# Eight-layer kernel: X read in four transfers, constants made inside the first attention's front

### What is the reference?

```python
def _L0_attn_a_ref(x, Wqkv, bqkv, Wout, bout):
    qkv = (x @ Wqkv + bqkv).reshape(B, L, 3, n_heads, head_dim)
    q, k, v = (qkv[:, :, 0], qkv[:, :, 1], qkv[:, :, 2])
    scores = jnp.einsum('bqhd,bkhd->bhqk', q, k) / math.sqrt(head_dim)
    bias = -jnp.abs(pos[None, :] - pos[:, None])
    scores = scores + slopes[None, :, None, None] * bias[None, None]
    probs = jax.nn.softmax(scores, axis=-1)
    out = jnp.einsum('bhqk,bkhd->bqhd', probs, v).reshape(B, L, D)
    return out @ Wout + bout

x = x + _L0_attn_a_ref(_layernorm(x), ...)   # then seven more layers
```

### What was edited?

X is read in four transfers, one for each sequence, with a semaphore each, and the mean of a sequence waits for its own. The constants are made inside the front of the first attention. GpSimd sets the ones and the value columns, which VectorE did before, and counts the distances. ScalarE converts the distance table before its first squares. VectorE makes the slopes and the bias rows between normalising the first sequence and its first bias add. SyncE stores the bias rows after the weights are in, the rows of ones first, and the wait for them stands before the first load of operands.

```diff
@@ norm_and_project
+        const, read = start or (None, None)
+        if start:
+            const.scratch(kk)
...
             def mean(s):
                 c = cut[s]
+                if start:
+                    dve.wait_ge(read[s], 16)
                 link(dve.tensor_reduce(neg_mean[:, c], X[:, c, :], AX, ALU.add))
...
             mean(0)
             mean(1)
             normalise_step(0)
+            if start:
+                const.make(dve, ident)
             dve.wait_ge(weights_in, 1)
             for s in range(BATCH):
                 take(s, 0)
...
+            if start:
+                const.take(act)
             spread(0)
             spread(1)
             keep_turned(0)
...
         def _(pool):
+            if start:
+                const.count(pool)
             for x in range(BATCH * UNITS):
...
             fetch(sp)
             sp.sem_inc(weights_in, 1)
+            if start:
+                const.keep(sp)
             for s in range(BATCH):
...
                         sp.wait_ge(stored[b], 16 * 3)
+                    if start:
+                        const.wait(sp)
                     operands.load(sp, 0, 0)
@@ class Constants
     def count(self, pool):
         half = SEQ // 2
+        pool.memset(self.rows[:, 3, :], 1.0).then_inc(self.ones_made, 1)
         away = self.away[:, :].bitcast(I32)
...
+        pool.memset(self.v_cols[:], 0.0).then_inc(self.cleared, 1)
+        pool.wait_ge(self.cleared, 1)
+        pool.memset(self.v_cols[:, :, :, :, HD:HD + 1], 1.0)
...
-    def make(self, dve, ident, ident_ready):
+    def make(self, dve, ident):
...
         link(last)
-        link(dve.memset(self.rows[:, 3, :], 1.0))
-        link(dve.memset(self.v_cols[:], 0.0))
-        link(dve.memset(self.v_cols[:, :, :, :, HD:HD + 1], 1.0))
-        dve.wait_ge(ident_ready, 2)
...
     def keep(self, sp):
+        sp.wait_ge(self.ones_made, 1)
+        for row in (0, 1, 2, 6, 7, 8):
+            sp.dma_start(self.bias_dram[row], self.rows[:, 3, :]).then_inc(self.kept, 16)
         sp.wait_ge(self.made, self.steps)
         sp.dma_start(self.bias_dram[3:6].rearrange("r h t -> h r t"), self.rows[:, 0:3, :]).then_inc(self.kept, 16)
-        for row in (0, 1, 2, 6, 7, 8):
-            sp.dma_start(self.bias_dram[row], self.rows[:, 3, :]).then_inc(self.kept, 16)
+
+    def wait(self, sp):
         sp.wait_ge(self.kept, 16 * 7)
@@ build
-        read = k.sem("x_read")
+        read = [k.sem(f"x_read{s}") for s in range(BATCH)]
...
-        with ExitStack() as inner, nc.Block() as block:
-            const.scratch(Kit(nc, inner))
-
-            @block.vector
-            def _(dve):
-                const.make(dve, ident, ident_set)
-
-            @block.scalar
-            def _(act):
-                const.take(act)
-
+        with nc.Block() as block:
             @block.sync
             def _(sp):
-                sp.dma_start(X[:, :, :], x_dram).then_inc(read, 16)
-                const.keep(sp)
-                sp.wait_ge(read, 16)
+                for s in range(BATCH):
+                    at = slice(s * TPB, (s + 1) * TPB)
+                    sp.dma_start(X[:, at, :], x_dram[:, at, :]).then_inc(read[s], 16)
...
-                const.count(pool)
```

More of the change, by code:

```diff
@@ L176, in norm_and_project @@
 def norm_and_project(nc, tag, X, w, V, parts_dram, scale, head_of, ident, safe, wide, operands, fetch,
-                     damp=None, prepare=None):
+                     damp=None, prepare=None, start=None):
     VERS = 1 if damp is None else 2
@@ L1254, in __init__ @@
         self.kept = k.sem("const_kept")
+        self.ones_made = k.sem("const_ones_made")
+        self.cleared = k.sem("const_cleared")
     def scratch(self, k):
@@ L1295, in keep, with attention_layer @@
     def keep(self, sp):
+        sp.wait_ge(self.ones_made, 1)
+        for row in (0, 1, 2, 6, 7, 8):
+            sp.dma_start(self.bias_dram[row], self.rows[:, 3, :]).then_inc(self.kept, 16)
         sp.wait_ge(self.made, self.steps)
         sp.dma_start(self.bias_dram[3:6].rearrange("r h t -> h r t"), self.rows[:, 0:3, :]).then_inc(self.kept, 16)
-        for row in (0, 1, 2, 6, 7, 8):
-            sp.dma_start(self.bias_dram[row], self.rows[:, 3, :]).then_inc(self.kept, 16)
+    def wait(self, sp):
         sp.wait_ge(self.kept, 16 * 7)
-def attention_layer(nc, tag, X, w, ident, operands, head_of, fetch, attend_all, safe, damp=None, prepare=None):
+def attention_layer(nc, tag, X, w, ident, operands, head_of, fetch, attend_all, safe, damp=None, prepare=None,
+                    start=None):
     with ExitStack() as stack:
@@ L1310, in attention_layer @@
         norm_and_project(nc, f"{tag}_qkv", X, w, V, operands.parts_dram, 1.0 / math.sqrt(HD), head_of, ident, safe,
-                         wide, operands, fetch, damp, prepare)
+                         wide, operands, fetch, damp, prepare, start=start)
         joined = k.sb(f"{tag}_joined", [P, TOK])
@@ L1330, in alibi_span, with alibi_attention @@
     return max(0, J * P - reach), min(SEQ, (J + 1) * P + reach)
-def alibi_attention(nc, tag, X, w, ident, parts_dram, const, head_of, fetch):
+def alibi_attention(nc, tag, X, w, ident, parts_dram, const, head_of, fetch, read):
     with ExitStack() as stack:
@@ L1353, in attend_all @@
             choose(nc, wide, direct, general)
-        attention_layer(nc, tag, X, w, ident, operands, head_of, fetch, attend_all, SAFE_BAND_SCORE)
+        attention_layer(nc, tag, X, w, ident, operands, head_of, fetch, attend_all, SAFE_BAND_SCORE,
+                        start=(const, read))
 def decay_attention(nc, tag, X, w, ident, parts_dram, const, head_of, fetch):
@@ L2792, in build @@
         parts, head = parts_dram, head_of[:, :]
-        todo = [("a", lambda w, fetch: alibi_attention(nc, "a", X, w, idn, parts, const, head, fetch)),
+        todo = [("a", lambda w, fetch: alibi_attention(nc, "a", X, w, idn, parts, const, head, fetch, read)),
                 ("m0", lambda w, fetch: moe_ffn(nc, "m0", X, w, idn, fetch)),
```

### What does the profiler show before the change?

The page is one execution under the profiler, slowest core; times in us unless marked ns, Lnnn a source line. Parts: engine busy times, 40 slices in busy tenths (PEclk is TensorE's granted clock), DMA queues, the critical chain, the costliest instruction groups (busy, mean ns, idle before and its releaser), DMA issues. The chain is left out here.

```text
span 3343.8 us, 52758 instructions
## 1 busy us (share of the span) xinstructions
PE 2896.5 (87%) x17952; PEld 1297.1 (39%) x17952; DVE 2164.3 (65%) x3644; ACT 2375.2 (71%) x3492; POOL 210.8 (6%) x177
## 2 busy tenths in 40 slices
PE   4788888899999578888989999969979756999996
PEld 2221221566776311111147666732237541111115
DVE  6677777677776767767767777769999861000004
ACT  5789789555444679999955554456635657999994
POOL 2000000100000310000010000010000010000002
PEclk8899899999999789999999999989989867999998
DMA  5445443000000444435300000000000014232320
GB/s 121 66 59 68 64 67 49 26 0 0 0 0 1 121 95 62 64 53 69 52 31 0 0 0 0 1 27 1 1 1 0 0 30 95 41 54 47 57 49 28
DMA packets 76709, 125.45 MB, mean 38 GB/s; under 512 B 12936, under 2 KB 28200, under 8 KB 75628
## 3 DMA queue, kind: packets, MB, share of 16 engines
q1 hardware_dynamic: 76492, 122.65, 21.6%
HBM read 87.49 MB, written 29.16 MB: 35 GB/s over the span
## 5 line engine op out<-in xcount | busy, mean ns | idle before, releaser
L1815 ACT ACTIVATE m_mix_hidden<-m_mix_up_ps 128x512 f32<-128x512 f32 x512 | 305.6, 597 | 294.2 <-PE m_mix_up_ps L1750 294.2
L1072 ACT ACTIVATE b_direct_probs<-b_direct_s_ps 128x1024 f32<-128x1024 f32 x512 | 473.7, 1094 | 19.2 <-PE b_direct_o_ps L984 12.0
L1758 PE MATMUL m_mix_down_ps<-m_w,m_mix_hidden 128*128 128x128 f32 x4096 | 474.8, 276 | 0.0
L1072 ACT ACTIVATE c_att_probs<-c_att_s_ps 128x1024 f32<-128x1024 f32 x512 | 470.2, 1220 | 4.4 <-PE c_att_o_ps L984 3.2
L1758 PEld LDWEIGHTS m_mix_down_ps<-m_w,m_mix_hidden 128*128 128x128 f32 x4096 | 467.2, 192 | 15.3 <-issue 15.3
L1072 ACT ACTIVATE a_direct_probs<-a_direct_s_ps 128x1024 f32<-128x1024 f32 (+10 forms) x512 | 432.1, 938 | 57.0 <-DVE a_direct_s_ps L1109 43.3
L1750 PE MATMUL m_mix_up_ps<-m_mix_ZT,m_w 128*128 128x512 f32 x1024 | 471.0, 618 | 0.0
L1109 DVE SCALAR_TENSOR_TENSOR a_direct_s_ps<-distance,slopes,a_direct_s_ps 128x512 f32<-128x512 f32 (+3 forms) x512 | 355.4, 732 | 116.5 <-PE a_direct_s_ps L964 105.1
L1106 DVE TENSOR_TENSOR b_direct_s_ps<-b_direct_s_ps,distance 128x512 f32<-128x512 f32 x512 | 335.9, 695 | 142.9 <-PE b_direct_s_ps L964 142.1
L1095 DVE COPY c_att_taken<-c_att_o_ps 128x512 f32<-128x512 f32 x32 | 22.1, 692 | 453.4 <-PE c_att_o_ps L984 453.4
L984 PE MATMUL b_direct_o_ps<-b_direct_probs,v_cols 128*32 128x512 f32 x2048 | 276.1, 612 | 14.2 <-DVE b_direct_taken L1095 13.2
(11 more groups left out here) (368 smaller groups left out, 3339.6 us busy)
## 6 DMA issues: line engine op xcount, KB each, us to landing
qk_parts<-b_qkv_parts SPq DMA_DIRECT2D x48, 256.0 KB, 3.3
qk_parts<-a_qkv_parts SPq DMA_DIRECT2D x24, 256.0 KB, 3.5
a_k_rows<-qk_parts SPq DMA_DIRECT2D x32, 192.0 KB
a_q_rows<-qk_parts SPq DMA_DIRECT2D x32, 192.0 KB
b_k_rows<-qk_parts SPq DMA_DIRECT2D x32, 192.0 KB
b_q_rows<-qk_parts SPq DMA_DIRECT2D x32, 192.0 KB
qk_parts<-c_split_parts SPq DMA_DIRECT2D x24, 256.0 KB, 3.0
c_k_rows<-qk_parts SPq DMA_DIRECT2D x32, 192.0 KB
```

Source lines behind the costliest of these rows:

```text
L1072: act.activation(probs[:, J % 2, j, lo:hi], s_ps[:, slot(hg, n), lo:hi], ACT.Exp).then_inc(exped, 1)
L1758: last = pe.matmul(down_ps[:, t % 2, e, :], hidden[:, e * HALVES + h, t * P:(t + 1) * P], w["w2"][:, e * HALVES + h, :], start=(h == 0), s ...
L1815: act.activation(hidden[:, f, :], up_ps[:, f % UP_BANKS, :], ACT.Silu).then_inc(silu_done, 1)
```

### What were the times without the change?

| what | value |
|---|---|
| time, median of 3 runs | 3351.36 us (3346.32 to 3351.9) |
| the profiled execution's own time | 3345.52 us |
| its span, first to last instruction | 3343.8 us |
| mean granted TensorE clock | 0.941 |
| busy: TensorE, ScalarE, VectorE, GpSimd | 87%, 71%, 65%, 6% |
| first block's bias rows issued from / for | 11.30 us / 2.73 us |
| first weight transfer of the front issued at | 15.70 us |
| first TensorE instruction | 24.58 us |

### What was expected?

It took the last wait in the first 35 us, the constants, to bound the front: first Square at 8.8 instead of 17.32 us, all 8.5 us reaching the end, 3351.4 to about 3342.5 us; 8 in 10 between 3336 and 3349.

### Faster or slower?

The changed kernel takes 3339.87 us (median of 9 runs, 3337.51 to 3349.0), beside 3350.28 us for the kernel before in the same comparison (9 runs, 3339.01 to 3356.88). The profiled execution of the changed kernel took 3340.86 us.

The account below looks back on a forecast made before the run.

Parts of the forecast that it names:

- The direction: Whole kernel: faster, chance 0.62; within 0.2% 0.33; slower 0.05.
- the main mechanism: Start of the kernel: the front no longer waits for the constants, and the whole 8.5 us gained reaches the end.
- the wait was for the constants and not for X: Kernel before: X landed 10.2 us after its issue at 0.88 us, but the front started only at 15.7 us.
- The term of the first Square: ScalarE's first Square, in the front: starts near 8.8 us instead of 17.32, 8.5 us earlier.
- the end of the first block: Block ahead of the front, with four X issues and a few short GpSimd operations: ends near 3 us.
- The rest of that chain: Front, ahead of the first Square: GpSimd's count ends near 7 us, ScalarE's 1.80 us table conversion near 8.8 us.
- the mean of the first quarter of X: Start of the front: a quarter of X is in by 5 us and its mean done by 6.5 us.
- The constants fit under TensorE: VectorE, between normalising and first bias add: about 6.5 us of constants fit in 7.07 us idle, half a microsecond left.
- The weights were in: Loads in the front: the weights queue behind X but are wanted only near 19 us.
- The rival: Long TensorE stages behind: shifted start meets another granted-clock pattern, eats the gain with 5.6 us run spread, ends 3355; slower 0.05.

### Why was the prediction right?

The forecast was 3342.5 us, 8.9 us below 3351.4; the measured gain was 8.4 us (4.7 to 11.7). The direction, the total and the main mechanism were right. That the total came so close is in part luck, for it is made of two terms, one smaller than forecast and one that was not forecast. (The forecast's own sum is a little off: 3351.4 less the 8.5 us that it had worked out is 3342.9.)

The main cause is that the constants no longer stand ahead of the front. The chain of the front hangs on ScalarE's first Square, and this came at 11.00 instead of 17.32 us, 6.3 us earlier. With X split into four transfers and the constants left in their own block it came at 17.29 us, no earlier at all; with the constants moved and X in one transfer it came at 12.59 us, and that kernel took 5.7 us less than the kernel before (1.3 to 9.7). That the wait was for the constants and not for X was thus right.

The term of the first Square was mis-sized: 8.5 us forecast, 6.3 measured. The step that failed is the end of the first block, which was to come "near 3 us". Four issues of X kept SyncE busy from 0.82 to 5.08 us, where one had taken 0.90 us, and the block ended near 5.4 us. With three of the four issues moved into the front the block ended near 2.4 us and the first Square came at 8.01 us. The rest of that chain was forecast well: GpSimd's rows of ones and its counting of distances took 3.7 us from their start (forecast 4), and ScalarE's conversion of the distance table 1.80. A second step failed without harm: the mean of the first quarter of X was to be done by 6.5 us and was done at 10.96, right behind the clearing of the value columns that the change gave to GpSimd; the table, which ended at 11.02, hid this.

The term that was missing lies behind the front. There VectorE writes a flag that chooses the way of the attention, and every engine reads it and branches. In the kernel before, VectorE came to its first addition of the attention 8.24 and 8.37 us after the flag (two profiles), released by nothing that the profile shows; in the changed kernel 5.63 us after it, released by TensorE. Four waits that hold nothing up, put into VectorE's front in the kernel before, gave 5.21 us as well, and X split with the constants left in place 5.61. So this second gain, 2.6 us in the profiles, came with every one of these edits of VectorE's code, also with those that left the start of the front where it was. In the time of the whole kernel it is not clear of noise by itself: with the four waits alone the kernel took 2.7 us less, between 6.4 less and 1.3 more. The two terms make 6.3 + 2.6 = 8.9 us, within the measured interval.

The constants fit under TensorE as forecast: 6.1 us on VectorE (18.16 to 24.25) against 6.5 forecast, with 1.06 us of idle time left. The weights were in before SyncE's first bias store at 11.94 us, and wanted at 21.43 us.

The rival was a shifted start that meets a worse pattern of clock. It did not decide the outcome, but the pattern does move microseconds. In the changed kernel's profile the front, from first Square to flag, took 72.6 us, 1.9 more than in the first profile of the kernel before, with TensorE at a granted clock of 0.50 for its second transposes; a second profile of the unchanged kernel before took 73.1 us. The changed kernel's profile was 8.9 us ahead at the end of the first attention (588.5 against 597.4 us) and only 4.7 us ahead at the end of the span, and two profiles of the unchanged kernel before had spans of 3343.8 and 3352.7 us.

### What carries over to other kernels?

Work that stands in a block of its own ahead of the first layer is paid for as far as it outlasts the arrival of the input (here 15.7 against 11.1 us); put under another engine's stretch, it costs only what does not fit, so look for the first engine that idles long enough. A block ends with its slowest issuer, and here four large transfers in a row held SyncE for 4.26 us: leave in the block only the issue that is needed first. Work that is handed to another engine can keep a neighbour from ending: VectorE's mean ended only right behind the value columns that GpSimd had been given, so look at the length of the neighbours' instructions too. Before a few microseconds are put down to a change, profile the unchanged kernel twice, and follow the shift from landmark to landmark: it can grow or shrink at places that the change never meant to touch.

### What did the hardware show that was not expected?

One issue of the whole of X, 2 MB, took SyncE 0.90 us; four issues of 512 KB took 4.26 us in the changed kernel, the first and shortest 0.44 us, the longest 1.60. With X in one transfer, the issue of the weights right behind it took 4.83 us, while the same weights issued later took 0.37 us (kernel before, at 15.70 us). So an issue behind a large transfer was held here. What holds it was not tried.

The last step of VectorE's mean, a scaling of 128x8 numbers, took 0.17 us while GpSimd was idle. Beside GpSimd's work it took 4.06 us in the changed kernel and 1.38 us with three of the four issues moved into the front, and both times it ended 0.03 us behind GpSimd's clearing of the value columns. The sum over X just before it took 1.22 us in either case, with GpSimd busy or idle. Why the one is held and the other not, no run here tried.

The way from the branch to the attention on VectorE differed by some 3 us with four waits more in its code ahead of the branch. The Trainium skill, "Runtime: NRT & Kernel Launch", section "Instruction fetch mechanics", says that a taken branch to code outside the part already fetched makes the engine wait for a fetch. The trace agrees as far as it goes: in the kernel before and in the changed one, five transfers of instructions stand 1.8 to 2.6 us behind the flag and four more 4.9 to 6.2 us behind it. But it does not say for which engine they are, and VectorE's first instruction behind the branch, a semaphore event, stands 5.2 us after the flag in both. The 3 us lie behind that event: the addition follows 3.0 us later in the kernel before and 0.4 us later in the changed one. That a fetch fills them is not shown.

TensorE's first projections in the kernel before ran at half the pace of the later ones. Its weight loads in the timeline:

```profile
29.59 0.34 PEld L248 LDWEIGHTS a_qkv_qk_ps<-a_qkv_XT,a_qkv 128*128 128x128 f32 x1 [0.52 <-issue]
30.44 0.34 PEld L248 LDWEIGHTS a_qkv_qk_ps<-a_qkv_XT,a_qkv 128*128 128x128 f32 x1 [0.52 <-issue]
...
31.76 0.19 PEld L248 LDWEIGHTS a_qkv_qk_ps<-a_qkv_XT,a_qkv 128*128 128x128 f32 x1 [0.24 <-issue]
32.19 0.19 PEld L248 LDWEIGHTS a_qkv_qk_ps<-a_qkv_XT,a_qkv 128*128 128x128 f32 x1 [0.24 <-issue]
...
40.08 0.34 PEld L248 LDWEIGHTS a_qkv_qk_ps<-a_qkv_XT,a_qkv 128*128 128x128 f32 x1 [0.52 <-issue]
40.93 0.34 PEld L248 LDWEIGHTS a_qkv_qk_ps<-a_qkv_XT,a_qkv 128*128 128x128 f32 x1 [0.52 <-issue]
```

They come 0.85 us apart, then 0.43 us, though the granted clock reads 1.00 from the start of the span to 38 us. That reading says nothing of the slow loads: the trace's records of the clock begin only at 31.35 us, just where the pace doubles, and the view shows 1.00 where there is no record. The loads at 40.08 and 40.93 us, 0.85 us apart again, stand in a stretch whose record reads 0.50, so 0.85 us is the pace of the lower level, 1.2 GHz, and the first projections ran at that level. In the second profile of the same kernel the records begin at 33.68 us, and the eight projections took 6.62 us instead of 5.46. When the clock rises thus differs from one execution to the next, and with it the length of the front, by some 2 us.
